# Attention, routing and experts on one core: the attention loop reordered over batch borders, and the negated maxima turned on VectorE

## Chip, core and metric

One core of a Trainium2 chip. The metric is the device time of one execution in microseconds (us); the kernel before has a median of 2627.06 us over three runs.

Engines by their short names: PE is TensorE (PEld its weight loads), DVE is VectorE, ACT is ScalarE, POOL is GpSimd, SP is the engine that issues most DMAs. PSUM is the memory PE writes its products to.

## What is computed

A transformer block on 16 batches of 512 tokens, 256 wide, all in fp32. Attention has 16 heads of 16, causal, with rotary positions; the feed-forward part has one shared expert and 32 experts of which each token takes the best 4.

```python
xn = _layernorm(x)
# attention
q, k = _rope(q, k)
scores = einsum('bqhd,bkhd->bhqk', q, k) * scale      # causal, softmax over k
out = einsum('bhqk,bkhd->bqhd', softmax(scores), v) @ Wo.T
# shared expert and 4 of 32 experts
logits = flat @ router_w.T + router_bias
topk_scores, topk_idx = top_k(softmax(logits), 4)     # then made to sum to 1
sel = the 4 chosen of (silu(flat @ gate_w) * (flat @ up_w)) @ down_w
y = sum(sel * topk_scores) + (silu(flat @ sgate_w.T) * (flat @ sup_w.T)) @ sdown_w.T
x + out + y
```

## The kernel before

It has three phases, one after the other. The *attention phase* (`phase_a`) goes over the 16 batches: layer norm, q, k, v, rope, attention, the shared expert, the router, and a scatter of every normed token to the region of each of its four experts (`values`, `table`). It stores x + attention + shared expert to `sum_dram`. The *expert phase* (`phase_bc`) goes over 288 blocks of 128 scattered tokens. The *last phase* (`phase_d`) adds the four results of each token to its sum. The change touches the attention phase alone.

**How a batch is cut.** The heads lie in four groups of four (`NG`, `GH`). For each group g:

- `s1`, six units u (`MAX_UNITS`): PE computes scores with queries on the partitions; DVE takes the negated maximum of each row (L715).
- `negsplit` (L726, L727): DVE splits each negated maximum into a high and a low part, since the matmuls that use it take fp32r.
- `negT`: PE turns these parts by a matmul with the identity `ident_r` (L945, 4 matmuls of 8 columns by 128), ACT copies them from PSUM to `neg_t` (L588), and SP sends two DMAs (L411) that put them as two more rows under q in `q_st`. Two rows of ones in `k_st` stand against them.
- `s2`, five units: PE computes the scores again, with keys on the partitions, and by the extra rows less their maximum (L962, mask L973); ACT takes the exponential into `probs` (L600).
- `av`, four steps: PE multiplies with v and a column of ones (L990). `avT`: DVE transposes in 32x32 blocks, divides by the sum, and for every second group transposes into `attn_t`.

Every unit of `s1` and `s2` takes one of two double banks of PSUM (`ps_u`), in turn, and waits until DVE or ACT has read the one before in it. `gate`, `up`, `negT`, `xT`, `qk`, `vr` and `rank` take three single banks (`ps_g`) in turn. `plans` works out which, and each handler waits accordingly.

**Other steps of a batch.** `gate`/`gth`/`up` (four each): the shared expert's hidden layer from `xn_t` (L915, ACT tanh L570, DVE L694 and L702). `down`/`oproj`: its second layer and Wo into one double bank (L1002, L1011); DVE adds x (L757) and SP stores the sum (L417). `lnA`, `lnB`, `lnC`, `xT`, `qk`, `vr`, `part0`: norm, transposes, projections and rope for the *next* batch; POOL adds (L481, L485). `stack`: 2 x 12 DMAs on SP (L391) spread q and k into `q_st` and `k_st`. `route`, `exps`, `rank`, `rankA` to `rankC`: router on DVE, ACT and PE. `copy`: ACT copies the normed x to `xs` (L578). `scat` (four a batch): POOL issues per step 4 x 2 indirect DMAs, one to `table` (L494), one to `values` (L496).

**Order and loop.** The list `ORDER`, written out by hand, sets each engine's order: an engine walks the list and issues what it has a part in. Steps in `NEXT_STEPS` work for the batch ahead. `run` issues `FIRST_STEPS`, the body for batch 0, a hardware loop over batches 1 to 14 with the same body, and a tail for batch 15. In the tail, `fill` makes POOL issue 32 more indirect DMAs behind the 32 of the scatters (L502), and `load_gu`, `load_d` bring the expert weights (8.4 and 4.2 MB, issued by ACT, L618, L625) into the space that the attention phase no longer needs, one piece after each `s2` from (0, 1) on.

In `ORDER` of before a batch begins with its own `gate` and `s1` 0 and ends with its own `av` 3, `avT` 3, `down` and `oproj`. `negT` stands two to five steps ahead of the first `s2` of its group: for group 0 there are `gate` 3 and `up` 3 between, for group 3 the four `av` steps of group 2:

```python
("negsplit", 0), ("gth", 2), ("scat", 1), ("s1", 1, 0), ("up", 2), ("s1", 1, 1), ("negT", 0), ("gate", 3),
("lnB",), ("lnC",), ("gth", 3), ("up", 3), ("s2", 0, 0), ...
("s2", 2, 4), ("negT", 3), ("av", 2, 0), ("av", 2, 1), ("av", 2, 2), ("av", 2, 3), ("s2", 3, 0),
```

## Time and profile before

| | us |
|---|---|
| median of three runs | 2627.06 |
| lowest, highest | 2602.19, 2631.36 |
| profiled execution, its own time | 2628.79 |
| its span, first to last instruction | 2627.0 |
| mean granted PE clock in it | 0.821 of full |

The page comes from one profiled execution. It gives for each engine its busy time, and in 40 slices of the span (65.7 us each) busy tenths, the clock that PE was granted (two levels, 1.2 and 2.4 GHz; a slice shows the mean), and DMA. Other views split it by line, by stretch of time (windows), or show instructions in order of time; a bracket behind an instruction gives how long its engine sat idle before it, and what ended that. "remote" and "issue" are waits whose end the profile can't tie to another engine's instruction. Matmuls overlap, so busy times on PE are a little more than what each adds.

### The profile page before, as it was taken

To read this page: it belongs to the slowest core of one execution; us is meant where nothing else is said; L and a number is where in the kernel's file an instruction comes from. 1 tells how busy PE (TensorE), PEld (TensorE's weight loads), DVE (VectorE), ACT (ScalarE), POOL (GpSimd) and SP (SyncE) were. 2 spreads that over 40 slices of the span, in tenths; PEclk is the share of its full clock that TensorE was granted. 3 is DMA by queue.
4 is the path that set the end of the run, shared out by engine and by line. 5 is a ranking of instruction groups with operands and counts; after the bars stand their busy time and mean duration, and the time that the engine had idled before them with its cause. 6 is when DMAs were issued, how large, how long until landed. Compare 5 with 4: busy or idle time off the path is not lost. (4 is left out here: it accounts for less than half of the span.)

```text
span 2627.0 us, 41196 instructions
## 1 busy us (share of the span) xinstructions
PE 1982.4 (75%) x10415; PEld 1172.7 (45%) x10416; DVE 1382.6 (53%) x3411; ACT 764.4 (29%) x1667; POOL 998.2 (38%) x993
## 2 busy tenths in 40 slices
PE   5778888877788787778788877883579898998800
PEld 2343443433344443334434333441257777777700
DVE  5645546454545655454565546452335555555567
ACT  1323223231323223132322313230224444444400
POOL 4533233443323344332334433237215555555500
PEclk8877888887787888877888887886679999999955
DMA  6051431405053250505315050532455554545489
GB/s 155 26 95 31 75 60 45 97 17 97 21 84 51 55 95 19 96 18 87 61 45 93 19 98 17 88 58 84 131 158 150 150 157 146 152 147 148 123 305 334
DMA packets 217741, 255.29 MB, mean 97 GB/s; under 512 B 74421, under 2 KB 166334, under 8 KB 217536
## 3 DMA queue, kind: packets, MB, share of 16 engines
q1 hardware_dynamic: 160000, 161.90, 29.5%
q0 software_dynamic: 35840, 71.63, 7.9%
q10 hardware_dynamic: 21824, 20.98, 2.5%
q14 instruction: 59, 0.48, 0.1%
q8 instruction: 18, 0.29, 0.1%
HBM read 112.54 MB, written 94.64 MB: 79 GB/s over the span
## 5 line engine op out<-in xcount | busy, mean ns | idle before, releaser
L715 DVE TENSOR_REDUCE neg<-ps_u 128x2 f32<-128x768 f32 (+3 forms) x384 | 392.9, 1044 | 362.8 <-remote 173.4
L494 POOL DMA_INDIRECT table<-entry,slot x256 | 254.3, 993 | 556.5 <-ACT xs L578 457.2
L1204 POOL DMA_INDIRECT y_dram<-yb,ent x288 | 283.4, 984 | 276.7 <-issue 152.6
L962 PE MATMUL ps_u<-q_st,k_st 50*128 50x512 f32 (+3 forms) x1024 | 204.8, 463 | 177.2 <-DMA q_st<-neg_t 97.5
L915 PE MATMUL ps_g<-we_gu 128*128 128x512 f32 x512 | 265.4, 651 | 69.7 <-DVE hid L702 53.9
L496 POOL DMA_INDIRECT values<-xs,slot x256 | 248.9, 972 | 83.3 <-issue 83.3
L600 ACT ACTIVATE we_d<-ps_u 128x1024 f32<-128x1024 f32 x160 | 163.4, 1023 | 343.1 <-PE ps_u L973 154.6
L931 PE MATMUL ps_u<-k_st,q_st 48*128 48x128 f32 (+3 forms) x1024 | 197.6, 424 | 76.6 <-DVE neg L715 28.6
L481 POOL TENSOR_TENSOR we_d<-we_d 128x512 f32<-128x512 f32 x64 | 81.4, 1272 | 441.3 <-DVE we_d L685 438.5
L962 PEld LDWEIGHTS ps_u<-q_st,k_st 50*128 50x128 f32 x1024 | 106.9, 241 | 278.4 <-issue 111.5
L600 ACT ACTIVATE probs<-ps_u 128x1024 f32<-128x1024 f32 x160 | 161.5, 1022 | 197.9 <-PE ps_u L973 168.9
L931 PEld LDWEIGHTS ps_u<-k_st,q_st 48*128 48x128 f32 x1024 | 92.9, 198 | 221.2 <-issue 110.2
L1255 PE MATMUL ps_u<-we_d,h_t 128*128 x576 | 177.3, 390 | 0.5 <-ACT h_t L1158 0.5
L915 PEld LDWEIGHTS ps_g<-we_gu 128*128 128x128 f32 x512 | 96.9, 205 | 159.6 <-issue 97.0
L990 PE MATMUL ps_av<-we_d,v_pad 128*32 128x512 f32 (+3 forms) x1024 | 116.0, 572 | 63.9 <-issue 44.0
L1241 PE MATMUL ps_g<-we_gu,x_t 128*128 x576 | 154.3, 392 | 3.2 <-issue 1.7
L1241 PE MATMUL ps_av<-we_gu,x_t 128*128 x576 | 153.6, 390 | 3.4 <-DVE x_t L1329 1.9
L1329 DVE COPY x_t<-ps_g 128x256 f32<-128x256 f32 x288 | 120.7, 419 | 55.4 <-PE ps_g L1230 48.6
L736 DVE STREAM_TRANSPOSE av<-ps_av 128x512 f32<-128x512 f32 x64 | 45.5, 712 | 190.8 <-issue 108.5
L973 PE MATMUL ps_u<-mask_kq,identb 128*128 128x256 bf16 (+1 forms) x640 | 141.4, 313 | 5.0 <-issue 5.0
L1230 PE MATMUL ps_g<-ident,xg 128*128 128x128 f32 x576 | 114.0, 281 | 38.3 <-DMA xg<-values 37.8
L570 ACT ACTIVATE we_gu<-ps_g 128x512 f32<-128x512 f32 x64 | 37.9, 592 | 353.6 <-PE ps_g L915 341.7
(157 smaller groups left out, 3162.9 us busy)
## 6 DMA issues: line engine op xcount, KB each, us to landing
xg<-values SPq DMA_DIRECT2D x288, 128.0 KB
ys<-y_dram SPq DMA_DIRECT2D x64, 512.0 KB, 5.3
q_st<-we_gu SPq DMA_DIRECT2D x192, 128.0 KB
k_st<-we_gu SPq DMA_DIRECT2D x192, 128.0 KB
we_gu<-x SPq DMA_DIRECT2D x16, 512.0 KB
xres<-x SPq DMA_DIRECT2D x16, 512.0 KB
sum_dram<-osum SPq DMA_DIRECT2D x16, 512.0 KB
we_gu<-wgu_e ACTq DMA_DIRECT2D x16, 512.0 KB
```

The lines of the kernel that those rows point to most:

```text
L494: pool.indirect_dma_start(table[:, :], bass.IndirectOffsetOnAxis(ap=slot[:, k:k + 1], axis=0), entry[:, k, :], None).then_inc(scattered, 16)
L496: pool.indirect_dma_start(values[:, :], bass.IndirectOffsetOnAxis(ap=slot[:, k:k + 1], axis=0), xs[:, k // TOPK, :], None).then_inc(scatte ...
L600: nc.scalar.activation(probs[g % 2][:, u, :], ps_u[env[1][step][0]][:, :, :].rearrange("p a n -> p (a n)"), ACT.Exp, scale=SCALE).then_inc ...
L715: nc.vector.tensor_reduce(neg[:, g % 2, i, :, k0:k0 + nk], ps[:, :, 0:nk * n].rearrange("p a (k n) -> p a k n", n=n), AX.X, ALU.max, negat ...
L915: ins = nc.tensor.matmul(ps[:, :], w_gu[:, c, lo:lo + P], xn_t[:, c, :], start=(c == 0), stop=(c == KC - 1))
L931: nc.tensor.matmul(ps[:, a, k * n:(k + 1) * n], q_st[rows, h, i * P:(i + 1) * P], k_st[rows, h, 0:n], start=(k == 0), stop=False, skip_gro ...
L962: nc.tensor.matmul(ps[:, a, lo:lo + n], k_st[rows, h, kt * P:(kt + 1) * P], q_st[rows, h, kt * P:SEQ], start=(lo == 0), stop=False, skip_g ...
L973: ins = nc.tensor.matmul(dst, identb[:], rhs, start=False, stop=True, skip_group_check=True)
L1204: pool.indirect_dma_start(y_dram[:, :], bass.IndirectOffsetOnAxis(ap=ent[k][:, 0:1], axis=0), yb[k][:, :], None, bounds_check=TOKENS * TOP ...
L1241: ins = nc.tensor.matmul(ps_gu[s][:, 0:2 * HE], x_t[s][:, c * P:(c + 1) * P], w_gu[:, bass.ds(e, 1), c, :], start=(c == 0), stop=(c == KC ...
L1255: nc.tensor.matmul(ps_y[s][:, 0:D], h_t[s][:], w_d[:, bass.ds(e, 1), :], start=True, stop=True).then_inc(y_ps, 1)
L1329: nc.vector.tensor_copy(x_t[s][:], ps_x[s][:, 0:D]).then_inc(xt_sb, 1)
```

## The change

- `ORDER` is written anew in four quarters, and a lap of the loop now spans a batch border. Quarter one holds `s1` of group 1, `av` 3 of the *previous* batch and its output (`out`), `s2` of group 0; two: `s1` 2, `av` 0, `s2` 1, and the next batch's `xT`, `qk` 0, `qk` 1, `vr`; three: `s1` 3, `av` 1, `s2` 2, `gate` and `up` 1 and 2, `qk` 2, `route` in three parts; four: `s1` of group 0 of the *next* batch, `av` 2, `s2` 3, `rank`, `qk` 3. Each `negsplit` now stands before the last `s2` of its quarter, and its group's first `s2` comes after the next quarter's `s1` 0, four `av` steps, `s1` 1 and more.
- `negT` no longer runs on PE and ACT. DVE turns the split maxima with four 32x32-block transposes, one for each 32 rows, inside `negsplit`. `neg`, `neg_p`, `neg_t` change their layout; the two DMAs a group carry the same 8 KB each, from 16 partitions by 128 elements in place of 4 by 512.
- `down` and `oproj` become four steps `out`, which take single banks and not a double one.
- `gate` and `up` read a second copy of the transposed x, `xn_g`, which ACT makes (two copies of 128x512) at the end of quarter four. The load of the next x is issued by ACT, not SP.
- The tail has a list of its own, `LAST_ORDER`, in which the loads of the expert weights begin with `s2` of group 2; an `EPILOGUE` holds `av` 3 and `out` of batch 15. `FIRST_STEPS` gains `s1` of group 0 and its `negsplit`. Batch 0 leaves out what would belong to a batch before it.
- The scatters and fills, the expert phase and the last phase are as they were.

The diff, cut to what the prediction speaks of:

```diff
 ORDER = [
...
+    ("rankC",), ("xload",), ("copy",), ("scat", 0), ("s1", 1, 0),
+    ("av", 3, 0), ("av", 3, 1), ("av", 3, 2), ("av", 3, 3), ("s1", 1, 1), ("avT", 3), ("gate", 0), ("placeV",), ("scat", 1),
+    ("s1", 1, 2), ("gth", 0), ("out", 0, 0), ("s2", 0, 0), ("s1", 1, 3), ("lnA",), ("s2", 0, 1), ("out", 0, 1),
+    ("s1", 1, 4), ("lnB",), ("s2", 0, 2), ("out", 1, 0), ("s1", 1, 5), ("s2", 0, 3), ("negsplit", 1),
+    ("lnC",), ("out", 1, 1), ("s2", 0, 4), ("negT", 1), ("store",), ("xres",),
+
+    ("s1", 2, 0), ("av", 0, 0), ("av", 0, 1), ("av", 0, 2), ("av", 0, 3), ("s1", 2, 1), ("avT", 0),
+    ("xT", 0), ("xT", 1), ("xT", 2), ("xT", 3), ("up", 0), ("s1", 2, 2), ("qk", 0), ("s2", 1, 0), ("s1", 2, 3),
+    ("s2", 1, 1), ("vr", 0), ("vr", 1), ("s1", 2, 4), ("part0", 0), ("s2", 1, 2), ("qk", 1), ("s1", 2, 5), ("s2", 1, 3),
+    ("negsplit", 2), ("vr", 2), ("vr", 3), ("s2", 1, 4), ("negT", 2), ("part0", 1),
+
+    ("s1", 3, 0), ("av", 1, 0), ("av", 1, 1), ("av", 1, 2), ("av", 1, 3), ("s1", 3, 1), ("route", 0), ("stack", 0),
+    ("scat", 2), ("scat", 3), ("gate", 1), ("avT", 1), ("s1", 3, 2), ("gth", 1), ("up", 1), ("s2", 2, 0), ("s1", 3, 3),
+    ("route", 1), ("s2", 2, 1), ("gate", 2), ("s1", 3, 4), ("s2", 2, 2), ("qk", 2), ("s1", 3, 5), ("route", 2), ("s2", 2, 3),
+    ("negsplit", 3), ("gth", 2), ("exps",), ("up", 2), ("s2", 2, 4), ("negT", 3), ("part0", 2),
+
+    ("s1", 0, 0), ("av", 2, 0), ("av", 2, 1), ("av", 2, 2), ("av", 2, 3), ("s1", 0, 1), ("avT", 2), ("gate", 3),
+    ("s1", 0, 2), ("rankA",), ("rank",), ("s2", 3, 0), ("s1", 0, 3), ("gth", 3), ("s2", 3, 1), ("up", 3), ("s1", 0, 4),
+    ("rankB",), ("s2", 3, 2), ("qk", 3), ("s1", 0, 5), ("s2", 3, 3), ("negsplit", 0), ("part0", 3), ("xng",), ("s2", 3, 4),
+    ("negT", 0), ("stack", 1),
 ]
 
 
-def attention_steps(with_next):
-    return [s for s in ORDER if with_next or s[0] not in NEXT_STEPS]
-
-
-def last_steps(order):
-
+LAST_ORDER = [
+    ("rankC",), ("fill_rows",), ("copy",), ("scat", 0), ("scat", 1), ("scat", 2), ("scat", 3), ("fill",), ("s1", 1, 0),
+    ("av", 3, 0), ("av", 3, 1), ("av", 3, 2), ("av", 3, 3), ("s1", 1, 1), ("avT", 3), ("gate", 0), ("placeV",),
+    ("s1", 1, 2), ("gth", 0), ("out", 0, 0), ("s2", 0, 0), ("s1", 1, 3), ("s2", 0, 1), ("out", 0, 1),
...
+    ("s1", 3, 0), ("av", 1, 0), ("av", 1, 1), ("av", 1, 2), ("av", 1, 3), ("s1", 3, 1), ("avT", 1),
+    ("s1", 3, 2), ("s2", 2, 0), ("s1", 3, 3), ("s2", 2, 1), ("s1", 3, 4), ("s2", 2, 2), ("s1", 3, 5), ("s2", 2, 3),
+    ("negsplit", 3), ("s2", 2, 4), ("negT", 3),
+
+    ("av", 2, 0), ("av", 2, 1), ("av", 2, 2), ("av", 2, 3), ("avT", 2), ("s2", 3, 0), ("s2", 3, 1), ("s2", 3, 2),
+    ("s2", 3, 3), ("s2", 3, 4),
+]
+
+EPILOGUE = [
+    ("av", 3, 0), ("av", 3, 1), ("av", 3, 2), ("av", 3, 3), ("avT", 3), ("out", 0, 0), ("out", 0, 1), ("out", 1, 0),
+    ("out", 1, 1), ("store",),
+]
...
+        if step[0] == "s2" and step[1] >= 2:
+            n = 2 if piece < 12 else 1
+            s += [("load_gu", piece + k) for k in range(n)]
+            piece += n
...
+     ("stack", 0), ("stack", 1), ("loaded", 1)] + [("s1", 0, u) for u in range(NU1)] + \
+    [("negsplit", 0), ("negT", 0), ("xng",), ("route", 0), ("route", 1), ("route", 2), ("exps",), ("rank",),
+     ("rankA",), ("rankB",)]
...
+def ahead_of(step):
+
+    if step[0] in NEXT_STEPS or (step[0] in ("s1", "negsplit", "negT") and step[1] == 0):
+        return 1
+    if step[0] in ("out", "store") or (step[0] in ("av", "avT") and step[1] == NG - 1):
+        return -1
+    return 0
...
+            def x_load(nb, step, env):
+
+                act.wait_ge(xn_ready, NT * nb)
+                act.dma_start(xin[:, :, :], x[bass.ds(nb * SEQ, SEQ), :].rearrange("(t p) d -> p t d", p=P)
+                              ).then_inc(x_in, 16)
+
+            def for_gate(nb, step, env):
+
+                act.wait_ge(pe["up"], NM * nb)
+                for c in range(KC):
+                    ins = nc.scalar.activation(xn_g[:, c, :], xn_t[:, c, :], ACT.Copy)
+                ins.then_inc(xg_ready, 1)
+
...
-            def negT(b, step, env):
-                g, bank = step[1], env[0][step, 0][0]
-                act.wait_ge(pe["negT"], NG * b + g + 1)
-
-                if g >= 2:
-                    act.wait_ge(neg_rows[g % 2], 32 * (2 * b + g // 2))
-                else:
-                    act.wait_ge(neg_rows[g % 2], 32 * 2 * b)
-                nc.scalar.activation(neg_t[:, g % 2, :].bitcast(F32R), ps_g[bank][0:NPART * GH, 0:SEQ],
-                                     ACT.Copy).then_inc(S["neg_t"], 1)
-
...
                 dve.wait_ge(S["row_max"], done("row_max", b, NU1 * g + NU1 - 1))
-                dve.wait_ge(pe["negT"], NG * b + max(0, g - 1))
+                dve.wait_ge(S["neg_t"], NG * b + g)
                 dve.wait_ge(neg_parts, NG * b + g)
-                n_ = neg[:, g % 2, :, :, :].rearrange("p t a k -> p (t a) k")
-                np_ = neg_p[:, g % 2, :, :, :, :].rearrange("p t a r k -> p (t a) r k")
-                back.link(b, nc.vector.tensor_copy(np_[:, :, 0, :], n_))
+                n_ = neg[:, g % 2, :, :, :].rearrange("p a k t -> p a (k t)")
+                np_ = neg_p[:, g % 2, :, :, :, :].rearrange("p a r k t -> p a r (k t)")
+                flat = neg_p[:, g % 2, :, :, :, :].rearrange("p a r k t -> p (a r k t)").bitcast(F32)
+                nc.vector.tensor_copy(np_[:, :, 0, :], n_).then_inc(neg_high, 1)
+                dve.wait_ge(neg_high, NG * b + g + 1)
                 nc.vector.tensor_tensor(np_[:, :, 1, :], n_, np_[:, :, 0, :].bitcast(F32), ALU.subtract
                                         ).then_inc(neg_parts, 1)
+                dve.wait_ge(neg_parts, NG * b + g + 1)
+                if g >= 2:
+                    dve.wait_ge(neg_rows[g % 2], NEG_ROWS * (2 * b + g // 2))
+                else:
+                    dve.wait_ge(neg_rows[g % 2], NEG_ROWS * 2 * b)
+                for lo in range(0, P, 32):
+                    ins = nc.vector.transpose(neg_t[:, g % 2, lo:lo + 32], flat[lo:lo + 32, :])
+                ins.then_inc(S["neg_t"], 1)
 
...
-            def negT(b, step, env):
-                g = step[1]
-                ps = bank_of(step, 0, env)
-                pe_.wait_ge(neg_parts, NG * b + g + 1)
-                for t in range(NT):
-                    ins = nc.tensor.matmul(ps[0:NPART * GH, t * P:(t + 1) * P],
-                                           neg_p[:, g % 2, t, :, :, :].rearrange("p a r k -> p (a r k)"), ident_r[:],
-                                           start=(t == 0), stop=(t == NT - 1), skip_group_check=True)
-                ins.then_inc(pe["negT"], 1)
...
+            def out_part(b, step, env):
+
+                p_, half = step[1:]
+                t = 2 * p_ + half
+                if half == 0:
+                    bank_of(step, 0, env)
+                ps = ps_g[env[0][("out", p_, 0), 0][0]][:, half * D:(half + 1) * D]
                 if t == 0:
-                    unit_of(step, env)
                     pe_.wait_ge(S["hidden"], done("hidden", b, NM - 1))
-                ps = ps_u[env[1][("down", 0)][0]]
                 for m in range(NM):
-                    nc.tensor.matmul(ps[:, t // 2, (t % 2) * D:(t % 2 + 1) * D], hid[:, m, t * P:(t + 1) * P],
-                                     w_d[:, m, :], start=(t % 2 == 0 and m == 0), stop=False, skip_group_check=True)
-
-            def oproj(b, step, env):
-                p_ = step[1]
-                ps = ps_u[env[1][("down", 0)][0]]
-                pe_.wait_ge(S["attn_t"], done("attn_t", b, KC - 1))
-                for t in (2 * p_, 2 * p_ + 1):
-                    for c in range(KC):
-                        ins = nc.tensor.matmul(ps[:, p_, (t % 2) * D:(t % 2 + 1) * D], attn_t[:, c, t * P:(t + 1) * P],
-                                               w_o[:, c, :], start=False, stop=(c == KC - 1), skip_group_check=True)
-                ins.then_inc(pe["sum"], 1)
+                    nc.tensor.matmul(ps, hid[:, m, t * P:(t + 1) * P], w_d[:, m, :], start=(half == 0 and m == 0),
+                                     stop=False, skip_group_check=True)
+                if t == 0:
+                    pe_.wait_ge(S["attn_t"], done("attn_t", b, KC - 1))
+                for c in range(KC):
+                    ins = nc.tensor.matmul(ps, attn_t[:, c, t * P:(t + 1) * P], w_o[:, c, :], start=False,
+                                           stop=(c == KC - 1), skip_group_check=True)
+                if half == 1:
+                    ins.then_inc(pe["sum"], 1)
```

## Rows read from the trace of the kernel before

**Rows 1.** The page: span, busy time by engine, granted PE clock in 40 slices

```profile
span 2627.0 us, 41196 instructions
...
PE 1982.4 (75%) x10415; PEld 1172.7 (45%) x10416; DVE 1382.6 (53%) x3411; ACT 764.4 (29%) x1667; POOL 998.2 (38%) x993
...
PEclk8877888887787888877888887886679999999955
```

**Rows 2.** Timeline of SP's queue (start, duration): stores of the sums, first, fifteenth, last

```profile
161.60 0.39 SPq L417 DMA_DIRECT2D sum_dram<-osum  x1
...
1773.68 0.42 SPq L417 DMA_DIRECT2D sum_dram<-osum  x1
...
1930.12 0.40 SPq L417 DMA_DIRECT2D sum_dram<-osum  x1
```

**Rows 3.** Windows, one lap: length, busy PE, PEld, DVE, ACT, POOL; clock, DMA

```profile
742.00:858.00 116.00, 93.01 (x490) 47.95 (x489) 60.94 (x129) 32.73 (x50) 41.77 (x40) 0.79 0.32 59
```

**Rows 4.** Timeline, first train of a lap: start, duration, instruction, [idle before it]

```profile
746.97 0.97 POOL L494 DMA_INDIRECT table<-entry,slot  x1 [31.71 <-ACT xs L578]
...
766.10 0.97 POOL L496 DMA_INDIRECT values<-xs,slot  x1 [0.30 <-issue]
...
757.13 0.49 PE L945 MATMUL ps_g<-ident_r,neg_p 128*8 128x128 f32 x4
...
773.17 0.80 PE L962 MATMUL ps_u<-q_st,k_st 50*128 50x512 f32 x2 [6.39 <-DMA q_st<-neg_t]
...
769.86 0.59 ACT L588 ACTIVATE neg_t<-ps_g 8x512 fp32r<-8x512 f32 x1 [15.67 <-remote]
...
769.72 1.22 DVE L715 TENSOR_REDUCE neg<-ps_u 128x4 f32<-128x1024 f32 x1 [6.28 <-remote]
```

**Rows 5.** Timeline, second train of the same lap

```profile
810.97 0.99 POOL L494 DMA_INDIRECT table<-entry,slot  x1
...
830.63 0.97 POOL L496 DMA_INDIRECT values<-xs,slot  x1 [0.30 <-issue]
...
811.17 0.50 PE L962 MATMUL ps_u<-q_st,k_st 50*128 50x512 f32 x2
...
837.13 0.79 PE L962 MATMUL ps_u<-q_st,k_st 50*128 50x512 f32 x2 [2.70 <-DMA q_st<-neg_t]
...
833.83 0.59 ACT L588 ACTIVATE neg_t<-ps_g 8x512 fp32r<-8x512 f32 x1 [3.94 <-remote]
```

**Rows 6.** Timeline, last batch: the train's last fill, ACT and DVE in it

```profile
1859.10 0.98 POOL L502 DMA_INDIRECT values<-zeros,fill_row  x1 [0.31 <-issue]
...
1841.94 1.02 ACT L600 ACTIVATE we_d<-ps_u 128x1024 f32<-128x1024 f32 x1 [10.18 <-remote]
...
1866.45 0.96 DVE L715 TENSOR_REDUCE neg<-ps_u 128x2 f32<-128x768 f32 x1 [46.16 <-remote]
```

**Rows 7.** Windows of 3 us, columns as in rows 3

```profile
812.00:815.00 3.00, 2.10 (x12) 0.90 (x12) 2.24 (x3) 1.19 (x2) 2.12 (x3) 1.00 0.13 44
815.00:818.00 3.00, 2.86 (x14) 1.80 (x15) 2.10 (x5) 1.81 (x2) 2.39 (x3) 0.54 0.14 44
```

**Rows 8.** Groups by line in one lap, 742 to 858: count, busy, mean ns, idle before

```profile
L715 DVE TENSOR_REDUCE neg<-ps_u 128x2 f32<-128x768 f32 (+3 forms) x24 | 24.6, 1044 | 21.9 <-remote 11.5 <-PE ps_u L935 8.5 <-issue 1.5
L736 DVE STREAM_TRANSPOSE av<-ps_av 128x512 f32<-128x512 f32 x4 | 2.8, 712 | 10.6 <-issue 6.2 <-PE ps_av L990 4.5
...
L945 PE MATMUL ps_g<-ident_r,neg_p 128*8 128x128 f32 x16 | 2.0, 251 | 2.4 <-DVE neg_p L727 2.3
...
L600 ACT ACTIVATE probs<-ps_u 128x1024 f32<-128x1024 f32 x10 | 10.1, 1022 | 10.6 <-PE ps_u L973 10.6
L546 ACT ACTIVATE we_gu<-we_d 128x512 fp32r<-128x512 f32 x4 | 2.5, 631 | 6.5 <-POOL we_d L481 6.5
```

**Rows 9.** Line 727 alone: ns min/median/max, first and last start

```profile
L727 DVE TENSOR_TENSOR neg_p<-neg,neg_p x64: 175/177/1268, 66.6 to 1904.3; 128x16 fp32r<-128x16 f32 x64
```

**Rows 10.** Window late in the last batch, columns as in rows 3

```profile
1910.00:1930.00 20.00, 18.64 (x106) 12.66 (x106) 4.69 (x9) 4.90 (x5) 0.00 (x0) 0.89 0.83 263
```

201 lines of the change are left out of this document (98 added, 103 removed), and 16 rows, old and new, of tables (LAST_ORDER, ORDER).

## Prediction

> **What bounds the kernel now.** I read the page, then busy time by stage, one lap of the batch loop by lines, and its instructions in order of time.
>
> The page puts TensorE (PE) at 75% of the span, VectorE (DVE) at 53%, and shows PE's granted clock moving up and down over the first 29 of 40 slices [rows 1]. Those slices are the attention phase, the only part that the change touches. Its laps are counted by the store of the sums: the first starts at 161.6, the one of batch 14 at 1773.7 and the last at 1930.1 [rows 2], so fourteen laps take 1612.1, or 115.2 us each, and the last batch takes 156.4.
>
> In one lap of 116 us PE is busy 93.0, idle 23.0, at a mean granted clock of 0.79; DVE is busy 60.9, ScalarE (ACT) 32.7, GpSimd (POOL) 41.8 [rows 3]. No engine is full. Two things keep PE from ending sooner.
>
> *The scatter trains.* POOL issues 32 indirect DMAs a lap in two trains of 16, one behind the other: 747.0 to 767.1 and 811.0 to 831.6, 20.1 and 20.6 us [rows 4, 5]. In the second half of each train ACT and DVE sit still though PE has long given them their input. negT of group 0 is issued on PE at 757.1; ACT copies it at 769.86, after 15.7 us idle, and DVE starts a max at 769.72: both 2.6 us after the train ended [rows 4]. In the second, ACT turns negT of group 3 at 833.83, 2.2 us after it [rows 5]. PE, which has two double banks for scores, soon has nothing free and waits; its next s2 starts at 773.17 and 837.13. The same shows larger in the last batch, where scatters and fills make one train of 82 us to 1860.1: ACT gets an exponential off only once in some 10 us, and DVE waits 46 us, to 1866.45 [rows 6]. So I take it that signals from PE are late while a train runs and come at once when it is over. Why is not seen here. Summed over the lap, PE idles about 10.5 us at each train and 2 in small waits.
>
> *The half clock.* PE falls to 1.2 GHz around each train, and not only after idleness: at 812 to 815 it is busy 2.1 of 3 us at full clock, and the next 3 us run at 0.54 [rows 7]. A pair of s2 matmuls takes 0.50 at 2.4 GHz [rows 5] and 0.80 at 1.2 [rows 4]. A mean clock of 0.79 means 42% of the lap, 49 us, at half; with about 20 of the 23 idle us in it, 29 busy us run at 1.6 times their time, which costs 11 us. PE's work at full clock is then 93 - 11 = 82 us a lap, with the 1.3 of negT.
>
> **The change, part by part, per lap.**
>
> 1. *negT leaves PE and ACT.* Four groups of 4 matmuls, 2.0 us busy a lap [rows 8]; overlapping what follows, they hold PE for 0.33 each, 1.3 us. ACT loses four copies of 0.59: covered by its 83 idle us.
> 2. *Sixteen 32-row transposes on DVE.* No row shows one this small. The nearest, 128x512, takes 0.71; DVE's smallest pieces here, 128x16, take 0.18 [rows 8, 9]. So 2.9 to 11.4 us; the block is nearer the small one, and I take 3. DVE goes from 61 to 64 us: hidden by its idle half, unless a train has put it behind. The subtraction beside it has taken 1268 ns instead of 177 when it met a POOL addition [rows 9]; that may now stand in the way of the transposes once a lap: 1.1 us, hidden likewise. The Trainium skill ("SBUF — State Buffer", Who interferes with whom) says that a VectorE instruction with two SBUF inputs contends with a GpSimd one that reads SBUF, and one with a single input does not: the 1268 ns agree for the subtraction, and by that rule the transposes themselves would never take that long. The rows alone would allow it for all sixteen, 17 us more on DVE. The DMA of the rows keeps its 8 KB in pieces of 512 bytes for 2 KB: its price (under 3.3 us from ACT's copy to s2, below) is not on the path in the new order.
> 3. *Chain to s2.* Now, when a train ends, ACT still must copy negT, SP send it, and s2 starts 773.17 - 769.86 = 3.3 us later; the second time 837.13 - 833.83 = 3.3 [rows 4, 5]. In the new order the maxima of a group are done a quarter of a lap ahead, with av, s1 and other PE work (over 6 us) between, and need no signal from PE in between. The 6.6 us go. What is late next is an exponential or a max of 1.02 that frees a double bank: 1.1 each, 2.2 back. Net -4.4.
> 4. *The order.* s1 of the next group now alternates strictly with s2 on two double banks. A step holds its bank 0.65 on PE plus a mean of 1.04 on DVE or 1.02 on ACT [rows 8], so where no other PE work stands between, PE waits about 0.5. I count eight such places in the four quarters: 4 us, against 2 small ones now, +2. Route, max and rope meet in the third quarter (about 19.6 us of DVE against some 20 of PE), and the second train now falls there (POOL comes to it after qk 1, not after qk 3). DVE comes out of that train with a few us to make up: between nothing and 6; I take +1.
> 5. *The trains stay*: 16 and 16 DMAs, back to back, since nothing but qk stands between scatters on POOL. During the first, PE now has the out steps (2.7 us each, a signal for every second one) instead of gate and up; I get PE dry at 14.5 us after its start and moving at 24, 9.5 us, against 10.5; for the second 10 against 10.5. About -1.5. The half clock I leave at 11.
> 6. *Moved with no price:* x load from SP's queue to ACT's (one issue of 0.4; on SP the two stack loads of 12 issues each no longer follow each other: stack 0 has a quarter of a lap to land before s1 of group 0 wants it, and the row DMAs of its quarter are issued before or well behind it). The copy xn_t to xn_g is twice 0.63 on ACT [rows 8], 1.3 of 83 idle. It can hold back one exponential by under 1 us, beside s1.
>
> Lap: -1.3 - 4.4 + 2 + 1 - 1.5 = -4.2; for interplay that I can't follow I give 1 back and take -3.2. Fourteen laps and batch 0: -48.
>
> *Ends.* Before the loop s1 of group 0 runs alone (+5), batch 0 has no av 3 and no out (-13). In the last batch the train of 82 us stands as it was (release about 90 us into it); behind it I count 20 + 14 + 8 us for three groups, 17 for av 3, avT and the four out steps, and 4 for half clock: 153 against 156. But the expert weights, spread over all s2 now, start at group 2: 12.6 MB at the 263 GB/s of 1910 to 1930 [rows 10] are 48 us, and from there to the end I count 37 to 42: +6. Ends: +5 - 13 - 3 + 6 = -5.
>
> Sum -53: span 2574, and with the 1.8 us between the profiled run's time (2628.8) and its span, 2576 us. That run lies 0.1% above the median of 2627.06.
>
> **Rivals.**
>
> *A. The new order rides over the trains.* If the two releases cost only what one bank costs, PE idles 3 to 5 us a train instead of 10, and the half clock shrinks by 5. Lap -4.2 - 11 - 5 = about -20, limited by PE's 81 and DVE's 64 plus its stops; half of that is as likely. 2576 - 15 x 8 = 2460, down to 2320 in full. For it: negT's signal was the one late longest (15.7). Against it: maxima and exponentials still need PE's signals, and there are still two double banks.
>
> *B. No change that can be measured.* The lap is set by the trains and the clock, neither of which is touched; the 6.6 us come back as waits of other steps. Lap 0 to -1, 2605 to 2625.
>
> *C. Slower: more laps at half clock.* One mechanism, in quarters three and four: s1 and s2 alternate with 0.5 us gaps, as at 812 to 815, where a stretch 70% busy was followed by 1.2 GHz [rows 7]. If 20 more busy us a lap run at 1.6 times, that is +12 - 3.2 = +9: 2629 + 135 = 2760; with 10 us, +3: 2670. It decides from about 5 more us at half clock on. [...] The Trainium skill ("TensorE: Matmul & The Clock Gate", What's actually happening) has the low clock as the default that activity lifts; rows 7 agree, and by it more gaps can only cost.
>
> *D. Slower: DVE in the third quarter.* If a transpose is near 0.71, DVE has 8 us more, and the train stops it 10 us in its fullest quarter; if 8 us of the two reach PE, the lap is -3.2 + 8 = +5: 2700. Against it: in the other quarters DVE has some 15 us of work in 20.
>
> **Chances.** Forecast (lap -1.8 to -6): 0.33. A: 0.20. B: 0.20. C: 0.17. D: 0.10. A measurement here tells about 1% (26 us, 1.7 us a lap) from no change. Faster by over 1%: 0.52; within: 0.20; slower: 0.28. The forecast alone: 2535 to 2602. Range for 8 in 10: 2470, half of A, to 2690, the mild end of C.
>
> **What would show it.** Right: no L945; small transposes of 0.2 us or less; trains of 16; both engines idle until 2 to 3 us after each; PE idle 8 to 11 us there; s2 waiting for ACT or a bank and never for the DMA of the rows; mean clock 0.77 to 0.82; lap about 112. Wrong: PE gaps under 5 us at a train (A); mean clock under 0.75 (C); DVE over 75% busy in the third quarter with PE waiting for L715 (D); expert loads that end over 20 us after the last sum.

## The result: 2.2% slower, where 2% faster was forecast

The changed kernel takes 2678.46 us (median of 10 runs, 2664.43 to 2688.25), the one before 2622.9 beside it: a ratio of 1.0218, with a 95% interval of 1.0185 to 1.025. The forecast was 2576 us, within 2470 to 2690. The sign was wrong.

The page of the kernel after, the same lines as [rows 1]:

```profile
span 2682.2 us, 40667 instructions
...
PE 1890.6 (70%) x10159; PEld 1103.9 (41%) x10160; DVE 1427.6 (53%) x3667; ACT 746.4 (28%) x1635; POOL 991.4 (37%) x992
...
PEclk7788788887888888787978788787688999999955
```

PE is busy 92 us less than before and the span is 55 us longer. SP's queue, the stores of the sums (first, fourteenth, last), against [rows 2]:

```profile
199.18 0.41 SPq L449 DMA_DIRECT2D sum_dram<-osum  x1
...
1759.06 0.40 SPq L449 DMA_DIRECT2D sum_dram<-osum  x1
...
2007.73 0.39 SPq L449 DMA_DIRECT2D sum_dram<-osum  x1
```

Thirteen laps take 1559.9 us, 120.0 each; the same thirteen of the kernel before took 1502.4 (161.60 to 1663.99), 115.6 each. So the laps alone lose 57.5 us, more than the whole loss of 55.2. The rest nearly cancels: the first store is 37.6 later (it now stands a quarter of a lap further on), the last two batches take 248.7 in place of 266.1, and from the last store to the end it is 674.5 in place of 696.9, in a part that the change doesn't touch (see the end).

Windows over these thirteen laps, the kernel before and then the one after (length, then busy PE, PEld, DVE, ACT, POOL, then the clock, DMA share, GB/s):

```profile
161.60:1663.99 1502.39, 1196.40 (x6346) 620.52 (x6345) 792.30 (x1666) 424.83 (x650) 541.58 (x520) 0.81 0.32 60
```

```profile
199.18:1759.06 1559.88, 1116.09 (x6144) 562.90 (x6148) 831.10 (x1873) 409.81 (x625) 536.61 (x520) 0.83 0.27 58
```

Per lap PE's busy time falls from 92.0 to 85.9 us and its idle time grows from 23.5 to 34.1. The saving in work is there, the clock is no worse; the whole loss is waiting. Where PE waits is in its timeline at the second train of a lap, to be read against [rows 5]. The engine is the third word, the idle time before an instruction stands in brackets. These are PE, ACT, DVE, and POOL's first and last DMA of the train (cut at the marks):

```profile
828.51 0.98 POOL L526 DMA_INDIRECT table<-entry,slot  x1 [0.15 <-issue]
...
833.60 0.49 PE L1008 MATMUL ps_u<-q_st,k_st 50*128 50x512 f32 x2
834.02 0.28 PE L1019 MATMUL ps_u<-mask_kq,identb 128*128 128x128 bf16 x2
840.66 0.69 PE L987 MATMUL ps_u<-k_st,q_st 48*128 48x384 f32 x2 [6.36 <-issue]
...
847.60 0.97 POOL L528 DMA_INDIRECT values<-xs,slot  x1 [0.30 <-issue]
...
850.22 1.02 ACT L635 ACTIVATE we_d<-ps_u 128x1024 f32<-128x1024 f32 x1 [15.66 <-remote]
...
851.66 0.96 DVE L750 TENSOR_REDUCE neg<-ps_u 128x2 f32<-128x768 f32 x1 [5.62 <-remote]
...
851.29 0.80 PE L1008 MATMUL ps_u<-q_st,k_st 50*128 50x512 f32 x2 [9.61 <-ACT we_d L635]
```

PE has issued the s2 unit that ACT is to take by 834.3, 5.8 us into the train, and stands still. ACT starts on it at 850.22, 1.65 us after the last DMA has been issued. PE idles 16.0 us here, and 15.2 at the first train of that lap (2.46, 2.90 and 9.82, the last to 790.10), where the kernel before idled about 10.5 at each.

### The profile page after: what moved, and what is told of

Same layout as the page of the kernel before. It is cut to its first block and busy times, and to the rows that moved or that the text cites. A ratio compares the mean times of both kernels' runs of the same rounds, so it can differ in the third digit from the quotient of the medians.

```text
span 2682.2 us, 40667 instructions
## 1 busy us (share of the span) xinstructions
PE 1890.6 (70%) x10159; PEld 1103.9 (41%) x10160; DVE 1427.6 (53%) x3667; ACT 746.4 (28%) x1635; POOL 991.4 (37%) x992
## 5 line engine op out<-in xcount | busy, mean ns | idle before, releaser
L750 DVE TENSOR_REDUCE neg<-ps_u 128x2 f32<-128x768 f32 (+3 forms) x384 | 401.3, 1046 | 673.7 <-remote 367.6
L1008 PE MATMUL ps_u<-q_st,k_st 50*128 50x512 f32 (+3 forms) x1024 | 176.5, 404 | 333.9 <-ACT we_d L635 236.7
L635 ACT ACTIVATE we_d<-ps_u 128x1024 f32<-128x1024 f32 x160 | 163.5, 1022 | 734.3 <-remote 482.3
L971 PE MATMUL ps_g<-we_gu 128*128 128x512 f32 x512 | 273.4, 661 | 0.0
L1008 PEld LDWEIGHTS ps_u<-q_st,k_st 50*128 50x128 f32 x1024 | 88.5, 200 | 424.6 <-ACT we_d L635 244.2
L1051 PE MATMUL ps_g<-w_d,hid 128*128 128x256 f32 x512 | 148.4, 442 | 0.0
L1382 DVE TENSOR_SCALAR wh<-ent 128x1 f32<-128x1 f32 x288 | 44.3, 154 | 175.6 <-ACT tnh L1197 110.3
L991 PE MATMUL ps_u<-mask_qk,identb 128*128 128x128 bf16 (+1 forms) x768 | 131.8, 257 | 0.0
L517 POOL TENSOR_TENSOR we_gu<-we_d,we_gu 128x512 fp32r<-128x512 f32 x64 | 81.4, 1272 | 124.8 <-ACT we_gu L592 124.8
```

The source lines that it names most:

```text
L635: nc.scalar.activation(probs[g % 2][:, u, :], ps_u[env[1][step][0]][:, :, :].rearrange("p a n -> p (a n)"), ACT.Exp, scale=SCALE).then_inc ...
L750: nc.vector.tensor_reduce(neg[:, g % 2, :, k0:k0 + nk, i], ps[:, :, 0:nk * n].rearrange("p a (k n) -> p a k n", n=n), AX.X, ALU.max, negat ...
L971: ins = nc.tensor.matmul(ps[:, :], w_gu[:, c, lo:lo + P], xn_g[:, c, :], start=(c == 0), stop=(c == KC - 1))
L991: ins = nc.tensor.matmul(dst, identb[:], mask_qk[:].rearrange("p (o n) -> p o n", o=1).broadcast_to([P, nk, P]), start=False, stop=True, s ...
L1008: nc.tensor.matmul(ps[:, a, lo:lo + n], k_st[rows, h, kt * P:(kt + 1) * P], q_st[rows, h, kt * P:SEQ], start=(lo == 0), stop=False, skip_g ...
L1051: nc.tensor.matmul(ps, hid[:, m, t * P:(t + 1) * P], w_d[:, m, :], start=(half == 0 and m == 0), stop=False, skip_group_check=True)
```

## Experiments

In each, the lap is the mean of thirteen, from the first to the fourteenth store. Runs of one group share a chip and its runs of the kernel before; these had medians of 2584.6, 2624.5, 2631.6, 2626.3 and 2589.5 us in the five groups, so small differences between groups are read from the ratios, not from the laps. Each lap comes from one profile. "Old" and "new" are the orders, "turn" is who turns the maxima.

| run | order, turn | indirect DMAs of a lap | lap us | ratio to before (95%) |
|---|---|---|---|---|
| before | old, PE | 2 trains of 16 | 115.6 | 1 |
| after | new, DVE | 2 trains of 16 | 120.0 | 1.0218 (1.0185 to 1.025) |
| a_noscat | new, DVE | 2 | 87.7 | 0.8329 (0.8304 to 0.8353) |
| b_noscat | old, PE | 2 | 88.2 | 0.8291 (0.8267 to 0.8315) |
| b_dve | old, DVE | 2 trains of 16 | 111.3 | 0.9886 (0.9858 to 0.9914) |
| a_spread | new, DVE | 4 trains of 8 | 110.0 | 0.9629 (0.9597 to 0.9661) |
| a_paced | new, DVE | 16 pairs behind PE's units | 93.6 | 0.8623 (0.8593 to 0.8654) |
| bd_paced | old, DVE | the same | 97.5 | 0.8917 (0.8883 to 0.8951) |
| b_paced | old, PE | the same | 97.4 | 0.8859 (0.8826 to 0.8893) |
| a_table | new, DVE | 2 trains of 8 | 102.3 | 0.9144 (0.911 to 0.9177) |
| a_hold | new, DVE | 2 trains of 16, satisfied waits | 121.7 | 1.0324 (1.0259 to 1.0388) |
| a_gap | new, DVE | copy after each pair, 3.69 us | 96.4 | 0.8743 (0.8689 to 0.8798) |
| a_gapshort | new, DVE | short copy after each pair, 3.27 us | 92.9 | 0.8539 (0.8498 to 0.858) |
| a_gap4 | new, DVE | short copy after each four | 98.0 | 0.9001 (0.8948 to 0.9055) |
| a_busy | new, DVE | 2, and 32 copies | 89.3 | 0.8306 (0.8258 to 0.8354) |
| a_single | new, DVE | 32 singles behind PE's units | 94.3 | 0.8619 (0.858 to 0.8658) |
| b_gap | old, PE | two copies after each pair, 3.84 us | 97.4 | 0.8847 (0.8813 to 0.888) |
| bd_gapshort | old, DVE | as a_gapshort | 91.5 | 0.8568 (0.8532 to 0.8604) |
| a_fewstack | new, DVE | 2 trains of 16, 8 of 24 stack loads | 114.8 | 0.9877 (0.9818 to 0.9936) |
| a_group | new, DVE | 2 trains of 16, units regrouped | 122.9 | 1.0392 (1.0332 to 1.0452) |

### Without the DMAs

Both kernels with two indirect DMAs of a batch left of 32, one to `table` and one to `values` (the expectations speak of one; the loop below keeps one pass, and a pass issues both):

```diff
-        SCATTERS = 2 * 16 * NT * TOPK
+        SCATTERS = 2 * 16
-                for k in range(TOPK * t, TOPK * (t + 1)):
+                for k in range(1 if t == 0 else 0):
```

> The new kernel with 31 of the 32 indirect DMAs of each batch left out (one entry row is still scattered; the expert phase then gathers blocks of the input, and the last stage sums rows of the input, so that shapes and transfers there stay; the output is not the reference's). Theory (trains): a train of 16 indirect DMAs costs the new order about 13 to 16 us of idle TensorE, twice a lap, 28 to 31 us; some of it hides waits that come back (about 5 us). The lap falls from 120.0 to about 95 us (90 to 99), TensorE stays busy 85 to 88 us of it and its idle before s1 and s2 for ScalarE and VectorE is under 8 us. Rival (unit waits): the new order makes TensorE wait for one fresh ScalarE or VectorE answer per unit with or without the DMAs; then the lap keeps at least 112 us.

> The kernel before with the same 31 of 32 indirect DMAs of each batch left out, and the expert phase and last stage on rows of the input in the same way. Theory: each train costs it about 10.5 us, and its own waits for the negated maxima (two to three us a quarter) stay: the lap falls from 115.2 to about 97 us (94 to 102), so that without trains the new order is ahead by 1 to 6 us a lap, not behind by 4.8. Rival (unit waits): the kernel before stays ahead of the new one by about 4 to 5 us a lap, as with the DMAs.

The laps fall to 87.7 and 88.2 us. The thirteen laps of a_noscat and of b_noscat in windows:

```profile
164.22:1304.58 1140.36, 1038.38 (x6136) 530.37 (x6136) 825.43 (x1873) 409.53 (x625) 157.29 (x130) 0.96 0.32 56
```

```profile
141.45:1288.33 1146.88, 1079.52 (x6346) 573.69 (x6345) 786.83 (x1666) 419.57 (x650) 157.92 (x130) 0.93 0.36 56
```

PE is busy 91% and 94% of them: this is the lap that these two orders need almost without scatters. The trains cost the new kernel 32.3 us a lap and the old one 27.4. Of that, 26.3 and 18.3 us are PE's idle time and 6.0 and 9.0 its busy time, which is longer at the lower clock (0.83 and 0.81 against 0.96 and 0.93 here). The theory put the two losses 7 and 9 us too small; its rival, that the new order waits by itself, is out. But the two laps are level within half a microsecond, so the change brings nothing that can be measured of its own either.

### The two halves of the change

The old order with only the maxima turned by VectorE:

```diff
-                back.link(b, nc.vector.tensor_copy(np_[:, :, 0, :], n_))
+                flat = neg_p[:, g % 2, :, :, :, :].rearrange("p a r k t -> p (a r k t)").bitcast(F32)
...
+                for lo in range(0, P, 32):
+                    ins = nc.vector.transpose(neg_t[:, g % 2, lo:lo + 32], flat[lo:lo + 32, :])
+                ins.then_inc(S["neg_t"], 1)
```

> The kernel before, its order kept, with only the negated maxima turned by VectorE in 32x32 blocks and the TensorE step and ScalarE copy for it gone. Theory: this half of the change does no harm; TensorE saves 1.3 us of busy time a lap and the chain to the first s2 some 2 to 4 us a quarter where it waits: the lap comes to 112 to 115 us, the whole to 2580 to 2625 us. Rival: VectorE's four transposes a quarter take the same SBUF path as the indirect DMAs' work on GpSimd and hold its trains, or VectorE is late behind its maxima; then the lap grows to 118 to 121 us and the whole to 2670 us, and the order is not to blame.

It is 1.1% faster than the kernel before, 30 us (2554.81 against 2584.56 on one chip), 2 us a lap by that; by the two profiles, of two chips, it is 4. By the windows of the thirteen laps it is PE's busy time that falls, 88.0 us a lap for 92.0, at the same idle time (23.3 for 23.5):

```profile
160.16:1607.58 1447.42, 1144.33 (x6138) 594.94 (x6137) 832.14 (x1874) 396.32 (x598) 538.00 (x520) 0.82 0.30 62
```

So the turning helps a little and the order loses: 1.0218 over 0.9886 is 3.4%, about 87 us. With the order goes all of the loss.

### What in the train costs

Shorter trains, by waits for the attention products, and the new order's two trains with only half of the DMAs:

```diff
                 pool.wait_ge(slots, b + 1)
+                if t > 0:
+                    pool.wait_ge(pe["av"], NG * b + t)
```

> The new kernel with its scatters spread: before each of the groups of eight indirect DMAs (tokens 1, 2 and 3 of four) GpSimd waits until TensorE has done the attention product of one more head group, so that one group of eight, about 10 us, runs in each quarter of a lap. Theory: TensorE's lateness grows in the second half of a long train (signals to ScalarE and VectorE come in ever larger steps), so four trains of 10 us cost 2 to 5 us each in place of two at 13 to 16: the lap falls to 100 to 112 us, the whole to 2500 to 2600 us (with the last batch slower or not by 10). Rival: the loss is per DMA, not per train (about 0.9 us of TensorE idle for each of 32): the lap stays at 118 to 122 us.

> The new kernel with its two trains kept in place but only half as long: the scatters of token rows are left out, the 16 scatters of entry rows stay (the expert phase gathers blocks of the input instead; the output is not the reference's). Theory (length of a train): two trains of eight cost less than half of two of sixteen (32 us): the lap comes to 92 to 100 us. Rival (per DMA): 87.7 + 16 x 0.7 to 1.0, that is 99 to 104 us. Second rival (the token rows' 64 KB transfers are what delays, not the issuing): the lap is at 90 us or under.

Over the lap with two DMAs, a_spread's 110.0 holds 22.3 us of loss for 30 more, 0.74 each; a_table's 102.3 holds 14.6 for 14 more, 1.04 each, and two trains of sixteen 1.08 each. The rival expected 99 to 104 for a_table, and it came there. The entry rows of a_table are 1/128 of the bytes of the token rows and cost as much each: it isn't the bytes moved. a_spread is 3.7% under the kernel before all the same.

Then pairs and singles, each held back until PE has done one more unit (a step of its own in POOL's order):

```diff
+            def pair(b, step, env):
+                j, name, g, u = step[1:]
...
+                pool.wait_ge(pe[name], NG * n * b + n * g + u + 1)
+                hold(pool, passed_pool)
...
```

> The new kernel with its 32 indirect DMAs of a batch issued as 16 pairs, each pair behind every second score unit of TensorE (about 5 us apart), in the last batch behind every unit, with the fill DMAs behind them in pairs in the same way. In a_spread four groups of eight left the lap at 110.0 us, 22 above the 87.7 without the DMAs; two trains of sixteen cost 32. Theory (length of a train): the loss per DMA grows with the length of the unbroken train, so pairs cost little: the lap falls to 89 to 98 us and the whole to 2250 to 2350 us. Rival (per DMA): each DMA costs about 0.7 us of TensorE's time wherever it stands: the lap stays at 107 to 112 us.

> The old order with VectorE's turned maxima (b_dve, lap 111.3) and the DMAs in pairs behind every second score unit in the same way. Theory: the 8.7 us by which the new order's lap (120.0) is above b_dve's is the new order's greater loss in a train; without trains both orders have nearly one lap, 89 to 98 us, within 2 us of a_paced (as 87.7 and 88.2 us without the DMAs). Rival: the new order loses by its units' order whenever any DMA runs; then this one is 5 us or more ahead of a_paced.

> The kernel before, with the DMAs in pairs in the same way, the maxima turned by TensorE. Theory: what VectorE's turning brings (4.2 us a lap between the kernel before and b_dve) is the chain to the first second-pass unit plus 1.3 us of TensorE; if it is fully paid for outside trains, this lap is 3 to 5 us above bd_paced's; if most of the 4.2 us is signals to ScalarE that a train delays, it is 0 to 2 us above it (the laps without DMAs, 88.2 against 87.7, speak for the second).

> a_paced (lap 93.6 us, whole 2259 us) with the 32 DMAs one by one, one behind each score unit, in place of pairs behind every second. Theory (length of an unbroken train): the rest of the loss, 5.9 us over the lap without DMAs, shrinks: lap 90 to 93 us, whole 2220 to 2255 us. Rival (the rest is due to work on GpSimd in front of its two rope additions, which wait behind the DMAs): the lap stays at 93 to 95 us or grows.

In a_paced the lap falls to 93.6, and the whole lies 13.8% under the kernel before: 0.2 us for each further DMA, so the rival of one price per DMA is out. Between b_paced and bd_paced there is nothing in favour of the turning (ratios 0.8859 and 0.8917), and PE's busy time is level too (86.0 and 86.1 us a lap): what it brings in b_dve it brings only beside the trains. Singles are no better than pairs (94.3 for 90 to 93); there the rival's range held, its reason wasn't looked into. In one lap of each timeline of POOL, DMAs that had fallen behind still followed each other at 1.27 us, up to six in a_paced and seven in a_single, so neither run is free of short trains.

Is it the word from PE, the semaphore steps, or the time between? Six more change only what stands between the DMAs of the trains, or in their place. a_hold has the first two added lines ahead of each DMA (the second is an empty semaphore step), a_gapshort the last three behind each pair, a_gap the same with a copy of 128x512, which takes 0.62 us and not the 1 expected, a_gap4 the short one after every fourth DMA; a_busy puts 32 such copies of 128x512 where the DMAs stood, and b_gap two copies of 128x96 behind each pair of the old order:

```diff
                 for k in range(TOPK * t, TOPK * (t + 1)):
+                    pool.wait_ge(slots, b + 1)
+                    hold(pool, passed_pool)
...
+                    pool.tensor_copy(spare[:, 1, 0:16], spare[:, 0, 0:16]).then_inc(spare_done, 1)
+                    pool.wait_ge(spare_done, NT * TOPK * b + k + 1)
+                    hold(pool, passed_pool)
```

> The new kernel, its two trains of sixteen where they are, with a satisfied wait and an empty semaphore step before each indirect DMA, as each pair of a_paced has before it. Theory (what counts is that GpSimd issues DMAs without a pause while TensorE's signals fall behind; in a_paced a pair waits for a TensorE signal and so cannot run ahead of it): nothing changes but a little time per DMA, the lap stays at 115 to 124 us. Rival (the semaphore step itself lets the signals through): the lap falls to 92 to 100 us.

> The new kernel, its trains where they are, with a copy of 128x512 on GpSimd (about 1 us) after each pair of DMAs, with no word from TensorE in it. Theory A (rate): at two DMAs per 3.5 to 4 us the signals keep up, TensorE waits little, the lap falls to 92 to 104 us. Theory B (feedback): the gaps alone are too short or are eaten up, and the loss per DMA stays at 0.7 to 1.0 us: lap 108 to 122 us.

> a_gap with the spacing copy cut to 128x16, so that a pair of DMAs takes about 3.0 to 3.3 us, between a_gap's 3.69 (lap 96.4 us) and the unbroken 2.55 (lap 120.0 us). Theory A (a queue that serves a DMA in a fixed time, so that the lateness grows with what is over its rate): lap between, 100 to 114 us. Theory B (any pause lets the signals through): lap 94 to 98 us.

> a_gapshort (a pause of about 0.7 us after every second DMA, a pair in 3.27 us, lap 92.9 us) with the pause only after every fourth DMA: four in about 5.8 us, a mean of 1.46 us per DMA against 1.64 there and 1.27 unbroken (lap 120.0). Theory A (rate: the DMA path serves one in some 1.4 to 1.6 us and what is over it piles up): lap 98 to 110 us. Theory B (the number without a pause: each pause lets all signals through): lap 93 to 96 us.

> a_noscat (lap 87.7 us) with 32 copies of 128x512 on GpSimd a lap in the place of the 32 indirect DMAs, so GpSimd is as busy in the same two stretches but issues no DMA. Theory (it is the issuing of DMAs that delays the signals): the lap stays at 87 to 92 us. Rival (any busy GpSimd delays the others, by SBUF or by its own signals): VectorE's instructions get longer in these stretches or the signals come late, and the lap is at 100 us or more.

> The kernel before with two short copies on GpSimd (128x96) after each pair of indirect DMAs, so that a pair takes about 3.5 to 4 us in place of 2.55. Theory (rate): as in a_gap (lap 96.4 from 120.0 us) the signals keep up and the lap falls from 115.2 to 96 to 101 us, the whole to 2310 to 2380 us. Rival (only the new order is helped by gaps): the lap stays above 108 us.

a_hold runs its DMAs 1.27 us apart as before and is no better than the kernel after. What a_gapshort adds to such steps is a copy of 0.2 us whose end POOL waits for. Its POOL timeline:

```profile
764.52 0.21 POOL L533 COPY spare<-spare 128x16 f32<-128x16 f32 x1
765.54 0.98 POOL L529 DMA_INDIRECT table<-entry,slot  x1 [0.81 <-issue]
766.82 1.00 POOL L531 DMA_INDIRECT values<-xs,slot  x1 [0.30 <-issue]
767.83 0.20 POOL L533 COPY spare<-spare 128x16 f32<-128x16 f32 x1
768.84 0.98 POOL L529 DMA_INDIRECT table<-entry,slot  x1 [0.81 <-issue]
```

A pair takes 3.3 us in place of 2.55, and the lap falls from 120.0 to 92.9, the whole to 2242.64 us, 14.6% under the kernel before. What PE's signals have become is in the view of one line: what ended the idle time of DVE's maxima (us, times), in after and then, complete, in a_gapshort:

```profile
L750 DVE TENSOR_REDUCE neg<-ps_u x384: 679/1087/1228, 42.8 to 1975.0; 128x4 f32<-128x512 f32 x64, 128x2 f32<-128x768 f32 x64, 128x2 f32<-128x1024 f32 x64
...
  remote: 367.6, 55
```

```profile
L756 DVE TENSOR_REDUCE neg<-ps_u x384: 683/1087/1228, 44.3 to 1506.0; 128x4 f32<-128x512 f32 x64, 128x2 f32<-128x768 f32 x64, 128x2 f32<-128x1024 f32 x64
...
  PE ps_u L997: 241.0, 131
  issue: 18.8, 16
```

A "remote" wait is one that no instruction of another engine in the profile ends; here PE had long issued the unit that was waited for, as at 834.3 above. The maxima have none left. ACT's exponentials waited so for 482.3 us in after, 156.3 in before, and 35.8 in a_gapshort. There it is two waits (1513.33 and 1545.19), both in the last batch, whose 32 fills still follow one another without a pause. The expectation that a pause of any kind lets the signals through (92.9 for 94 to 98) was nearer than that of a lap in between. But a_gap4, with the same pause half as often, lies at 98.0, the lower end of what the mean rate was to give: one pause of 0.7 us in four DMAs takes away most of the lateness, not all. The kernels have such pauses of themselves: in thirteen laps of after, four trains stop once for 4 to 7 us behind one of their first four DMAs, and at these PE idles 7 to 10 us, at the others 12 to 18. b_gap shows the same cure on the old order (115.6 to 97.4). a_busy shows that a busy POOL isn't the cause: 32 copies of 0.63 us with their waits cost 1.6 us a lap.

### Why the new order loses more in the same train

> The new kernel with the steps of its first and third quarter regrouped: the four remaining first-pass units, which need only VectorE's answers, and the products beside them come ahead of the second-pass units, which need ScalarE's; all else, the trains too, is kept. Theory (alternation): TensorE stopped 5.8 us after the start of the third quarter's train, where the first second-pass unit stands, and in b_dve's first train only after 15 us of other work; with the units regrouped TensorE works further into each train, so the lap falls from 120.0 to 108 to 115 us. Rival (the new order's loss has another cause, such as the stacked rows' transfers beside the train): the lap stays at 117 to 123 us.

> The new kernel with 8 of the 24 transfers of stacked rows a batch (the other rows of the stacked operands keep constants, so the output is not the reference's); the trains are whole. Theory (the train alone delays the signals): lap 114 to 121 us. Rival (the train collides with the stacked rows' transfers, which in the new order run in the first microseconds of both trains, 76 to 87% of the DMA engines' time at 830 to 838 us): the lap falls to 95 to 108 us.

> The old order with VectorE's turned maxima (b_dve) and a_gapshort's short copy after each pair. Theory: the new order is ahead by some microseconds a lap once the trains cost little, as a_paced (93.6) is of bd_paced (97.5): lap 96 to 98 us, whole 2310 to 2340 us. Rival (the orders are level, as without any DMA, 87.7 against 88.2): lap 92 to 94 us.

a_group moves four s1 units ahead of the s2 units in the quarters with trains:

```diff
-    ("s1", 1, 2), ("gth", 0), ("out", 0, 0), ("s2", 0, 0), ("s1", 1, 3), ("lnA",), ("s2", 0, 1), ("out", 0, 1),
-    ("s1", 1, 4), ("lnB",), ("s2", 0, 2), ("out", 1, 0), ("s1", 1, 5), ("s2", 0, 3), ("negsplit", 1),
+    ("s1", 1, 2), ("gth", 0), ("out", 0, 0), ("s1", 1, 3), ("lnA",), ("out", 0, 1),
+    ("s1", 1, 4), ("lnB",), ("out", 1, 0), ("s1", 1, 5), ("s2", 0, 0), ("s2", 0, 1), ("negsplit", 1),
```

It is slower still (122.9), so this regrouping is no cure. It doesn't settle the cause, though. PE's time over the thirteen laps, from the windows (us a lap; "at the trains" is from POOL's first DMA of a train to 4.5 us after its last has begun, added up from PE's timeline):

| run | busy | idle | of it at first, second train |
|---|---|---|---|
| before | 92.0 | 23.5 | 8.0, 10.3 |
| b_dve | 88.0 | 23.3 | 8.8, 10.9 |
| after | 85.9 | 34.1 | 14.5, 12.7 |
| a_fewstack | 86.1 | 28.6 | 10.6, 11.6 |
| a_group | 91.6 | 31.3 | 11.2, 6.7 |

In a_group PE idles less at the trains than in after, 17.9 for 27.2 us, as its theory had it. The lap grew because PE idled more elsewhere and was busy for 5.7 us more. So where the s2 units stand does bear on the loss at a train. a_fewstack leaves the trains and the order and thins what runs beside them:

```diff
-        STACK_DMAS = NSTACK * 2 * 2
+        STACK_DMAS = 2 * 2
-                    for s in range(NSTACK):
+                    for s in range(1):
```

Its lap falls by 5.2 us, to 114.8, and the whole to 0.9877 of the kernel before, as much as b_dve's 0.9886: without 16 of the 24 loads the order's 3.4% is gone by the ratios, though the lap is still 3.5 us over b_dve's 111.3. The 5.5 us of idle time that it saves are all but 0.5 at the trains. The theory's range (114 to 121) took its lap in; the rival's (95 to 108) did not, but the loads that it names are what this run takes away. What the same leaving out would bring the old order was not run, so that they cost less there is argued, from SP's timeline, the kernel before and then the one after:

```profile
835.93 3.81 SPq L391 DMA_DIRECT2D q_st<-we_gu  x6
839.78 3.80 SPq L391 DMA_DIRECT2D k_st<-we_gu  x6
843.75 3.75 SPq L391 DMA_DIRECT2D q_st<-we_gu  x6
847.55 3.80 SPq L391 DMA_DIRECT2D k_st<-we_gu  x6
```

```profile
763.50 3.82 SPq L432 DMA_DIRECT2D q_st<-we_gu  x6
767.36 3.81 SPq L432 DMA_DIRECT2D k_st<-we_gu  x6
...
828.47 3.79 SPq L432 DMA_DIRECT2D q_st<-we_gu  x6
832.31 3.81 SPq L432 DMA_DIRECT2D k_st<-we_gu  x6
```

Before, all 24 are issued after both trains of the lap (747.0 to 767.1 and 811.0 to 831.6, [rows 4, 5]). After, twelve run into the first train (from 765.89) and twelve begin with the second (828.51), each a DMA in 0.64 us on top of POOL's one in 1.27. And PE is dry 6 us into either train; in b_dve's first train, with no stack load beside it, after 15 (this train stops for 3.27 us behind its second DMA; in the twelve others, which don't, it is 14.5 to 14.8). That is typical: PE's first wait of over 2 us comes, in the median of thirteen laps, 5.8 and 7.3 us into the two trains of after, 7.5 and 10.2 in a_fewstack, 14.5 and 17.5 in b_dve. So the loads are a part of it, and the rest lies with the order of the steps, as a_group's trains say too. How much is whose stays open. PE in b_dve:

```profile
847.92 0.50 PE L950 MATMUL ps_u<-q_st,k_st 50*128 50x512 f32 x2
848.35 0.28 PE L961 MATMUL ps_u<-mask_kq,identb 128*128 128x128 bf16 x2
857.75 0.80 PE L950 MATMUL ps_u<-q_st,k_st 50*128 50x384 f32 x4 [9.11 <-ACT we_d L589]
```

With the pauses in, the orders are level: 0.8539 for the new one and 0.8568 for the old (intervals 0.8498 to 0.858 and 0.8532 to 0.8604). Only a_paced and bd_paced set them apart (0.8623 and 0.8917), where the DMAs are tied to units that lie differently in the two. Not tried: the stack loads moved off the trains in the new order, with all 24 kept.

## Why the prediction was wrong, step by step

The step that failed is the fifth, with the sixth beside it: PE's waits at the two trains were taken as 19.5 us a lap and as untouched by the new order, and they were 31.2 in the lap shown. That the 2678 us still lie within 2470 to 2690 is luck: the upper end came from the half clock of rival C, which didn't get worse.

1. *negT leaves PE:* right. No L945; that alone was 24.8 us busy in thirteen laps, 1.9 a lap.
2. *Transposes:* right. The view of their line in after, all 256 between 199 and 204 ns, is 3.2 us a lap for 3 taken:

```profile
L772 DVE STREAM_TRANSPOSE neg_t<-neg_p x256: 199/199/204, 50.2 to 1977.3; 32x32 f32<-32x32 f32 x128
```

   None was stretched by a POOL addition. Rival D, which hung on 0.71, is out.
3. *The chain to s2:* too large. In the laps s2 no longer waits for the row DMA, as said. But steps 1 and 3 together were put at 5.7 us a lap, and b_dve gives 2 by its ratio (4 by profiles of two chips); with the DMAs apart, b_paced against bd_paced, nothing. And what b_dve gives is busy time: PE's idle time, which the 4.4 us of step 3 should have cut, is 23.3 for 23.5. The 3.3 us of copy and DMA stood behind a train's end, where ACT and DVE had other late work as well; that this other work took their place is the likely reason, not shown by a run.
4. *Small waits:* right in kind. Outside the trains PE's waits were of 0.4 to 2.1 us. Almost without DMAs the new lap keeps 7.8 us idle, the old one 5.2, so +2.6 for the +2 and +1 taken.
5. *"The trains stay", 9.5 and 10 us:* the step that failed. PE was to be dry 14.5 us after the first train's start and moving at 24. It was dry at 6 (765.89 to 772.1) and moving at 24.2. The release was right, the running dry was not: 15.2 and 16.0 us, 31.2 for the 19.5 taken. I had taken the lateness of signals as a fixed property of a train's second half. It isn't: in the first train DVE started the max of a unit at 771.09 that PE had ended at 768.03, 5 us into the train, and with fewer loads beside the train PE ran dry later (a_fewstack).
6. *"Moved with no price":* where the missing load stood. The text names stack 0 and the issues of twelve, and asks only whether they land in time. It doesn't ask what else runs where they now stand. a_fewstack gets 5.2 us a lap back by leaving 16 of the 24 out; what the order of the steps adds by itself (a_group) has no price of its own.

*Half clock:* left at 11 us and even better, 0.83 for 0.81 over the laps. Rival C is out as a mechanism although its 2670 is near the result: PE idled, it didn't run slowly. *Rival A* was the right question with the wrong lever: a lap near 94 is there (a_paced), by pacing the DMAs and not by the order. *Rival B*, no change, is what the runs almost without DMAs show (87.7 and 88.2). *Ends:* from the first store, last batches and end together -2.3 us for -5 taken, but by chance: 37.6 - 17.5 in the attention phase, where the last train still stops PE (29.93 us once, 17.75 at its end), and -22.4 in the untouched rest.

Of the forecast's own tests, PE idle 8 to 11 us at trains was the one that failed, and the lap, 120.0 for about 112, followed; the mean clock, 0.83 for 0.77 to 0.82, missed on the good side.

## What to carry to other kernels

When engines wait "remote" while one queue issues DMAs back to back, treat the issue rate as a resource of its own: try a short pause between pairs (0.7 us here; 14.6% of the whole on the new order, 14.3% with the old one and turned maxima) before reordering any compute. When a change moves a step that issues DMAs, lay its new place over those of every other queue, not only over the steps that need its data. And find what a stall would leave behind by leaving it out once: the lap almost without DMAs, 88 us for both orders, tells that between these two orders of the compute there was half a microsecond to win, and at the trains 27 to 32.
